# The second layer's bias of a two-layer recurrence: from a TensorE product into VectorE additions

**Trace summary.** One profiled execution on the slowest core, in us unless ns is written; L12 is line 12 of the kernel. 1 busy time (PEld: TensorE's weight loads), 2 busy tenths in 40 slices (PEclk: granted clock), 3 DMA queues, 4 the chain that ended last, 5 costly groups with the idle time before them and its releaser, 6 DMA issues.

```text
span 364.9 us, 23285 instructions; the slowest of 8 cores (358.7 to 364.9 us)
## 1 busy us (share of the span) xinstructions
PE 334.2 (92%) x9977; PEld 316.6 (87%) x9977; DVE 263.6 (72%) x1293; ACT 249.1 (68%) x1198; POOL 116.6 (32%) x330
## 2 busy tenths in 40 slices
PE   2577859999999999999999999999999999999974
PEld 0145649999999999999999999999999999999873
DVE  1686877998887867777777777777777777766643
ACT  5665654776677777777777777777777777766632
POOL 2001212333333333333333333333333333333311
PEclk9997666888888888888889999999999999996666
DMA  6993000000000001000000000101000000000000
GB/s 181 298 317 132 2 2 4 4 33 5 32 6 4 32 4 35 4 34 4 33 4 33 6 32 4 35 4 35 4 33 5 32 8 11 26 6 31 5 31 31
DMA packets 5431, 14.11 MB, mean 39 GB/s; under 512 B 720, under 2 KB 976, under 8 KB 5328
## 3 DMA queue, kind: packets, MB, share of 16 engines
q1 hardware_dynamic: 5328, 12.62, 10.7%
HBM read 8.43 MB, written 4.19 MB: 35 GB/s over the span
## 4 chain that ended last, share of the span: by engine, by line
PE 84%; DVE 8%; ACT 4%; issue 2%; DMA 1%; POOLq 0%; POOL 0%; ACTq 0%; DVEq 0%
PE acc L376 28%; PE acc L366 26%; PE acc L346 17%; PE acc L348 9%; PE acc L342 3%; DVE w_lo_in L744 1%; ACT squares L491 1%; DVE arg L800 1%; DVE z L787 1%; ACT h L564 1%; DVE x_peak_parts L656 1%; DMA small_in<-small 1%; PE gate L327 1%; DVE w_lo_rec L744 0%; ACT h_parts L569 0%
## 5 line engine op out<-in xcount | busy, mean ns | idle before, releaser
L787 DVE TENSOR_REDUCE z<-acc 128x32 f32<-128x64 f32 (+1 forms) x389 | 94.6, 244 | 76.8 <-PE acc L376 56.5
L346 PE MATMUL acc<-x_parts,w_hi_in 128*128 128x128 f16 (+1 forms) x768 | 127.9, 253 | 0.0
L348 PE MATMUL acc<-x_parts,w_lo_in 128*128 128x64 f16 (+1 forms) x768 | 117.7, 215 | 0.0
L366 PE MATMUL acc<-h_parts,w_in 128*128 128x16 f16 x2816 | 111.4, 170 | 4.8 <-ACT h_parts L598 3.5
L376 PE MATMUL acc<-h_parts,w_in 128*128 128x32 f16 x2816 | 107.7, 177 | 0.2
L938 POOL TENSOR_TENSOR x_leaked<-h,leak 128x64 f32<-128x64 f32 x127 | 42.5, 335 | 195.1 <-DVE h_parts L808 195.1
L366 PEld LDWEIGHTS acc<-h_parts,w_in 128*128 128x128 f16 x2816 | 94.5, 97 | 7.2 <-ACT h_parts L598 4.2
L376 PEld LDWEIGHTS acc<-h_parts,w_in 128*128 128x128 f16 x2816 | 90.1, 96 | 0.6 <-DVE h_parts L808 0.2
L346 PEld LDWEIGHTS acc<-x_parts,w_hi_in 128*128 128x128 f16 x768 | 76.1, 104 | 2.8
L348 PEld LDWEIGHTS acc<-x_parts,w_lo_in 128*128 128x128 f16 x768 | 76.1, 103 | 0.1
L558 ACT ACTIVATE gate<-z 128x32 f32<-128x32 f32 x256 | 51.0, 201 | 30.1 <-DVE z L787 13.9
(11 more groups left out here) (100 smaller groups left out, 273.4 us busy)
## 6 DMA issues: line engine op xcount, KB each, us to landing
out<-outs SPq DMA_DIRECT2D x15, 256.0 KB, 2.2
x_in<-x SPq DMA_DIRECT2D x5, 512.0 KB, 18.0
w_rec<-wh SPq DMA_DIRECT2D x4, 512.0 KB, 12.8
x_in<-x SPq DMA_DIRECT2D x6, 256.0 KB, 11.0
w_in<-wz SPq DMA_DIRECT2D x2, 512.0 KB, 5.9
w_in<-wx SPq DMA_DIRECT2D x2, 512.0 KB, 13.5
out<-outs SPq DMA_DIRECT2D x1, 192.0 KB, 1.9
out<-outs SPq DMA_DIRECT2D x1, 64.0 KB, 1.5
```

Source lines behind the costliest of these rows:

```text
L346: nc.tensor.matmul(acc, w_hi[layer][W_IN][:, k, cols], x_parts[:, :, :, k, :], start=False, stop=False, skip_group_check=True)
L348: mm = nc.tensor.matmul(acc[:, 0], w_lo[layer][W_IN][:, k, cols], x_parts[:, 0, :, k, :], start=False, stop=False, skip_group_check=True)
L366: mm = nc.tensor.matmul(acc[:, 0, at, :], w_rec(layer, step, 1)[:, k, g * P:(g + 1) * P], h_parts[layer][:, k, 0, :], start=first and step ...
L787: nc.vector.tensor_reduce(z[layer][:, of(ks), :], acc(chunk), AXIS.X, ALU.add).then_inc(z_made[layer], 1)
```

**Timings so far.**

- time before: 361.42 us (361.38 to 362.88)
- profiled execution: span of the slowest core (core 2): 364.9 us, all cores 358.7 to 364.9 us
- PE busy: 334.2 us (92%)
- DVE busy: 263.6 us (72%)
- ACT busy: 249.1 us (68%)
- POOL busy: 116.6 us (32%)
- chain that ended last: PE 84%, DVE 8%, ACT 4%

**Task.**

```python
def _L0_cond_ref(h_t, z, W, b, alpha):
    Wh, Wz, leak = W[:, :D], W[:, D:], 1.0 - alpha
    def step(h, z_t):
        gate = jax.nn.sigmoid(h @ Wh.T + z_t @ Wz.T + b)
        h_new = jnp.tanh(h * leak + gate * z_t)
        return (h_new, h_new)
...
def _L1_cond_ref(x, h0, Wx, Wh, b):
    xw = jnp.einsum('ntd,dh->nth', x, Wx) + b
    def step(prev_h, xw_t):
        next_h = jnp.tanh(xw_t + prev_h @ Wh)
        return (next_h, next_h)
...
    x = x + _L0_cond_ref(cond_1024, x, L0_cond_W, L0_cond_b, L0_cond_alpha)
    x = x + _L1_cond_ref(x, cond_1024, L1_cond_Wx, L1_cond_Wh, L1_cond_b)
```

**Change tried.** Layer 1's bias is scaled into a wide tile (`b_wide`, 128 x 64) once for each of two sets of scales. For steps 0 to 119 of layer 1 TensorE no longer makes the bias product; VectorE adds the first of the two sums and `b_wide` into `z_part`, and then the second sum and `z_part` into `z`, where it summed both in one reduce. Steps 120 to 127 (the last two chunks) stay as they were. Step 0 gets one more addition.

```diff
+            def bias_on_pe(layer, chunk):
+                return layer == 0 or chunk * CHUNK[1] >= ALONE
+
             def product_in(layer, c, g, ks):
...
-                if ks[0] == 0:
+                if ks[0] == 0 and bias_on_pe(layer, c):
                     nc.tensor.matmul(acc[:, 0], b_stat[layer][:, cols],
                                      scale_row[layer][epoch_of(c * CHUNK[layer])][:, :CHUNK[layer] * B],
                                      start=first, stop=False, skip_group_check=True)
+                    first = False
                 for k in ks:
                     nc.tensor.matmul(acc, w_hi[layer][W_IN][:, k, cols], x_parts[:, :, :, k, :],
-                                     start=False, stop=False, skip_group_check=True)
+                                     start=first and k == 0, stop=False, skip_group_check=True)
...
+            def fill_b_wide(epoch):
+                nc.vector.tensor_scalar(b_wide[epoch][:, :, :], b_in[:, K:2 * K].unsqueeze(2).broadcast_to([P, K, B]),
+                                        scales[1][epoch][:, SCALE:SCALE + 1], None, ALU.mult).then_inc(b_wide_made, 1)
...
                     dve.wait_ge(rec_done[layer], nth(layer, step, n))
-                    if step:
+                    if layer and 0 < step < ALONE:
+                        both = acc1[chunk % 2][:, :, :, at, :]
+                        dve.wait_ge(b_wide_made, 1 + epoch_of(step))
+                        nc.vector.tensor_tensor(z_part[:, :, :], both[:, 0], b_wide[epoch_of(step)][:, :, :],
+                                                ALU.add).then_inc(z_part_made, 1)
+                        dve.wait_ge(z_part_made, step + 1)
+                        nc.vector.tensor_tensor(z[1][:, :, :], both[:, 1], z_part[:, :, :], ALU.add).then_inc(z_made[1], 1)
+                    elif step:
                         nc.vector.tensor_reduce(z[layer][:, of(ks), :], acc(chunk), AXIS.X, ALU.add).then_inc(z_made[layer], 1)
...
                 if at == TAKE1:
                     take_scales(1, 0)
                     dve.wait_ge(scales_made[1], 1)
-                    fill_scale_row(1, 0)
+                    fill_b_wide(0)
...
                 if at == EPOCH_TURN + 5:
                     fill_scale_row(1, 1)
+                    fill_b_wide(1)
```

More of the change, by code:

```diff
@@ L161, in cond_recurrences @@
         z_first = per_layer(sb, "z_first", [P, 2, K, B])
+        z_part = sb("z_part", [P, K, B])
+        b_wide = [sb(f"b_wide{e}", [P, K, B]) for e in range(2)]
         x_leaked = sb("x_leaked", [P, 4, K, B, 2])
@@ L208, in cond_recurrences @@
         hi_made, lo_made, h_made = (per_layer(sem, n) for n in ("hi_made", "lo_made", "h_made"))
+        b_wide_made, z_part_made = sem("b_wide_made"), sem("z_part_made")
         x1_made, out_made, stored = sem("x1_made"), sem("out_made"), sem("stored")
@@ L413, in input_products @@
                             pe.wait_ge(w_lo_made[1][W_IN], W_PIECES)
-                        if g == 0 and ks[0] == 0:
-                            pe.wait_ge(scale_row_made[1], 1 + epoch_of(c * CHUNK[1]))
+                        if g == 0 and bias_on_pe(1, c):
+                            pe.wait_ge(scale_row_made[1], 1)
                         pe.wait_ge(x_lo_made[1], nth_piece(1, (c + 1) * CHUNK[1] // PIECE - 1))
@@ L792, in sum_parts @@
                         dve.wait_ge(z_step[layer], 2 * (n + 1))
-                        nc.vector.scalar_tensor_tensor(z[layer][:, of(ks), :], z_first[layer][:, 1, of(ks), :],
+                        nc.vector.scalar_tensor_tensor((z_part if layer else z[0])[:, of(ks), :],
+                                                       z_first[layer][:, 1, of(ks), :],
                                                        from_first[:, :], z_first[layer][:, 0, of(ks), :],
-                                                       ALU.mult, ALU.add).then_inc(z_made[layer], 1)
+                                                       ALU.mult, ALU.add).then_inc(z_part_made if layer else z_made[0], 1)
+                        if layer:
+                            dve.wait_ge(z_part_made, 1)
+                            dve.wait_ge(b_wide_made, 1)
+                            nc.vector.tensor_tensor(z[1][:, :, :], z_part[:, :, :], b_wide[0][:, :, :],
+                                                    ALU.add).then_inc(z_made[1], 1)
             def gate_input(step, n):
```

**After the run.** Run time went up by 5.4%.

The changed kernel takes 381.91 us (median of 6 runs, 381.45 to 382.59) beside 362.63 us for the kernel before; the ratio is 1.0537, with a 95% interval of 1.0504 to 1.0571. It is about 19 us slower. The ratios leave out slow executions, over 1.5% above the fastest of the same kernel: 367.87 us of the kernel before here, and 371.68 us of the run with the load in the idle time.

A forecast was written before the change was run, and what follows sets the result against it. TensorE sets the pace, with VectorE's latency nearly closing a loop. Stalls of 55 x 0.10 + 64 x 0.15 = 15 us, less about 1.8 us, gave 13 us slower: 374.5 us, range 366 to 383.

The forecast's parts named there:

- TensorE is the pace setter but VectorE closes a loop with almost nothing to spare: Steady state: TensorE issues without gaps, 2.34 us a step; VectorE's reduce delays layer 0's cuts, nearly closing a loop.
- The hold of the new pair: VectorE's two additions hold layer 0's following cut for 0.40 us, 0.19 more than the reduce's 0.21 us.
- only half of the removed product's 0.03 us counts: TensorE's 120 removed bias products save at most 3.6 us; in a VectorE-closed loop half counts, about 1.8 us.
- What hides of the added time: Between the first cut's end and TensorE's use lie 0.09 us, of which about 0.05 is for the signal.
- Steps at the lower clock: At granted clock 0.8 TensorE's own work is longer, so 55 of 119 steps stall only 0.10 us each.
- The strongest other side: The two additions' extra stays within the 0.09 us, gaining the whole 3.6 us: 358 us; chance of faster 0.07.

The follow-up runs named there:

- the run with the load in the idle time: The kernel before with one useless 128-element VectorE addition per step, in 119 steps, just ahead of layer 1's sum: 367.65 us, ratio 1.0123.
- The two added loads: The kernel before with a useless VectorE addition between layer 1's sum and layer 0's cuts: 384.29 us with 128 elements, 376.55 us with 64.

**Why it came out so, and where the prediction was right or off.**

The main cause: VectorE's two additions stand between layer 1's products and the cuts of layer 0's new state, for which TensorE waits in the same step. They hold these cuts for 0.40 us where the one reduce held them for 0.21 us, and there was less than 0.01 us to spare, so TensorE stands still for the difference: the time from the products with the rounded state to those that need the cuts went from 0.31 to 0.50 us. A step went from 2.339 to 2.506 us at full clock; 119 steps make 19.9 us, and 381.9 us beside 362.6 us were measured. With only the additions, and the product kept on TensorE, the kernel took 384.5 us. With the old reduce and one addition of no use put behind it, 384.3 us for 128 elements and 376.6 us for 64, though layer 1's sum came no later than in the kernel before.

Point by point:

- That TensorE is the pace setter but VectorE closes a loop with almost nothing to spare, although VectorE is idle a moment earlier: right. The page's 92% for TensorE and 72% for VectorE don't show it; the order of VectorE's instructions does. The same kind of addition put into the idle time just ahead of the sum left a steady step at 2.338 us, and put behind the sum made it 2.531 us.
- The hold of the new pair, 0.225 + 0.04 + 0.14 = 0.40 us: right in each term (0.225, 0.035 and 0.14 us). The Trainium skill, "VectorE: DVE Perf Modes", section on the TRN2 errata, gives (N + 151) / 0.96 ns for an fp32 tensor_tensor, measured there at 512 and 2048 elements; for 64 that is an estimate of 224 ns. The traces agree with 224 and 225 ns, with one input in PSUM.
- That only half of the removed product's 0.03 us counts while VectorE closes the loop: right by the traces. Back in the changed kernel it made a step 0.015 us longer, 1.8 us in all; the times, 384.5 beside 381.9 us, differ by 2.6 us and don't tell half from all of the 3.6 us. Without the additions its removal took 0.025 us from a step by the trace, 2.9 us in all. The medians, 362.1 us beside 362.5 us with a ratio of 0.994 to 1.002, don't settle that gain; those of the executions in which every core had a mean clock of 0.93 or more show it, 360.1 us beside 362.5 us.
- What hides of the added time: mis-sized. From 0.09 us between the first cut's end and its use the prediction took 0.05 us for the signal and left 0.04 us to hide in every step. In the kernels that stall, the products that need the cuts start 0.24 us after the start of the first cut, which lasts 0.18 us, so the signal takes 0.06 us. The lines that the prediction read had 0.27 us there, and 0.03 us to spare; but only two of each four steps had that, those with the bias product just ahead, and the change takes this product away. The other two had 0.24 us and nothing to spare. The two added loads show under 0.01 us a step. Over 119 steps the 0.03 us that were counted too much are 3.6 us.
- Steps at the lower clock: the step that failed most visibly. The prediction took 55 of 119 steps at a stall of 0.10 us because the slowest core of the profiled execution had a clock of 0.81 for a third of the span. That execution was not typical: its span of 364.9 us is longer than the time before of 361.42 us that the prediction added to. On the core at full clock the step was 2.339 us and not 2.453 us, and in 18 of 20 executions of the kernel before, all cores had a mean clock of 0.93 to 0.96. No trace shows what a steady step of the changed kernel costs at the lower clock, so the 0.10 us itself stays untried. Its own 0.15 us over all 119 steps, less 1.8 us, would have been 16 us, and with the smaller slack 19.6 us, where it said 13 us and 19.3 us were measured. Both sizes erred to the same side, and the measured 381.9 us lies near the upper end of the range of 366 to 383 us.
- The strongest other side, additions so short that their extra fits into the slack, didn't happen: the extra was 0.19 us and the slack under 0.01 us.

Layer 1's own state was no cause in the changed kernel: it was ready 0.41 us before TensorE took it. It is the next limit, though. With the cuts put ahead of the additions the kernel took 401.9 us, and in the trace layer 0's gate waited on ScalarE for layer 1's state and an input piece to be through, a quarter of a microsecond in a step. That this wait makes all of that loss wasn't tried, and an order that serves both layers wasn't found.

**What to carry to other kernels.**

When two recurrences share an in-order engine, ask of each instruction what stands behind it, not only what it feeds: work for the layer with time to spare delays the layer that has none. An idle gap ahead of an instruction says nothing of the room behind it; adding a harmless instruction of known length in both places measures each. Read what a loop has to spare over a whole period of its pattern, here four steps, and ask whether the change takes away the very work that made the room. Size a loss at the clock that the timed runs have, by comparing cores of one profile, since the slowest core's trace may be the least typical.

**What the runs showed of the hardware.**

- A dependent pair on VectorE is dear for its size: the second addition starts 0.26 us after the first, where an instruction that needs nothing of its predecessor starts 0.13 to 0.14 us after it. The Trainium skill, "VectorE: DVE Perf Modes", section "The DRAIN you can't avoid", tells of eight copies that took the same 13.88 us with a semaphore after each as with one at the end; no run here has that case. Where the next instruction waits for that semaphore, the traces here show 0.12 us more.
- An addition with both inputs in SBUF took longer beside GpSimd. The run with the load in the idle time, core 7 (GpSimd, then VectorE):

```profile
199.70 0.46 POOL L985 TENSOR_TENSOR outs<-x,h 128x128 f32<-128x128 f32 x1 [0.36 <-DVE h_parts L810]
...
199.88 0.43 DVE L920 TENSOR_TENSOR more_out<-more_in 128x128 f32<-128x128 f32 x1
...
202.22 0.27 DVE L920 TENSOR_TENSOR more_out<-more_in 128x128 f32<-128x128 f32 x1
```

  It took 0.43 us where it started under GpSimd's addition, and then ended 0.15 us after that one, and 0.27 us alone; the two alternate from step to step. The Trainium skill, "SBUF — State Buffer", section "SBUF: two separate sides", calls the port pair that the two engines share an exclusive lock, under which the later one waits for the whole instruction of the first, for a VectorE instruction with two SBUF inputs against a GpSimd one that reads SBUF. The trace is in keeping with it: the addition ended only after GpSimd's. The lock itself wasn't tried.
- In the kernel before, TensorE had no gap from 60 to 180 us and yet a granted clock of 0.81 on core 2, between its two levels, beside 1.00 (2.4 GHz) on core 6 with the same work. Why those cores were granted less wasn't tried.
